# Batch 0's ctx rounding, column adds and one split moved between VectorE, ScalarE and Pool

### Which function is being tuned?

```python
def block(x, ctx, g_xattn, g_ffn):                 # x: 2 x 512 x 1024, ctx: 2 x 1024 x 1024, float32
    def fake_quant(v, s, z):
        return (clip(round(v / s + z), 0, 255) - z) * s
    x = x + tanh(g_xattn) * matmul(fake_quant(layernorm(x)), fake_quant(ctx))
    y = layernorm(x)
    gate = softmax(y @ W_gate.T)                   # 8 experts
    thr = sigmoid(y @ W_thr + b_thr) * 0.125
    w = where(gate >= thr, gate - thr, 0)
    w = w / sum(w)                                 # a sum of 0 is taken as 1
    moe = einsum(y @ A_w, w, B_w) * 2              # 8 experts of rank 16
    return x + tanh(g_ffn) * (y @ W_base.T + b_base + moe)
```

### What does the change do?

- Pool, instead of VectorE, turns the bytes of batch 0's ctx chunks 2, 4 and 6 into bf16. Chunk 2 stands ahead of Pool's constants and of tile 3's coefficients.
- All eight column adds of batch 0 are Pool's; for the half tiles listed in `cols_first` the column is added ahead of the product, so that the product waits for Pool.
- The bound of weight tile 0 goes from VectorE to ScalarE, behind A's. VectorE's reduction over group 0 comes after product (0, 0, 1) instead of before it.
- The low half of tile 1's natural-order operand goes from VectorE to Pool. VectorE's bound of weight tile 5 comes later.
- Four of the seven weight halves that TensorE flipped inside tile 0's first piece go into its second piece, and the bounds of group 2 are flipped and spread later.
- The first-layernorm statistics of batch 1's first three tiles, and their coefficients on Pool, come after tile 0 is finished, so that Pool's bias add of tile 0 stands ahead of them.
- In tiles 1 to 7 the flip of `hw` and the first two `moe` pieces come two blocks later in the third piece.

```diff
--- before.py
+++ after.py
@@ -96,8 +96,8 @@
     turn_of = {key: n // NS + 1 for n, key in enumerate(chunks)}
 
 
-    act_bounds = [("A", 0), ("W", 1), ("W", 2), ("W", 3), ("W", 4), ("W", 6), ("W", 7)]
-    dve_bounds = [("W", 0), ("gates", 0), ("W", 5)]
+    act_bounds = [("A", 0), ("W", 0), ("W", 1), ("W", 2), ("W", 3), ("W", 4), ("W", 6), ("W", 7)]
+    dve_bounds = [("gates", 0), ("W", 5)]
     bound_column = {("A", 0): 0, ("gates", 0): 1}
     bound_column.update({("W", o): 5 + o for o in range(O // P)})
 
@@ -110,7 +110,7 @@
         if t == A1_AFTER:
             flips += [("cols", 1, 0), ("cols", 1, 1)]
         if t == 0:
-            flips += late[3:5] + [("bounds", 2)] + late[5:12]
+            flips += late[3:6] + [("bounds", 2)] + late[6:12]
         flips += [("hw", t, 0)]
         if t == 0:
             flips += late[12:]
@@ -145,9 +145,10 @@
     split_no = {key: n for n, key in enumerate(split_keys)}
 
 
-    col_adds = [(0, 0, 1), (0, 1, 1), (0, 0, 2), (0, 0, 3), (0, 1, 2), (0, 1, 3)]
+    col_adds = [(0, 0, 0), (0, 0, 1), (0, 0, 2), (0, 0, 3), (0, 1, 0), (0, 1, 1), (0, 1, 2), (0, 1, 3)]
     col_adds += [(1, 0, 0), (1, 0, 1), (1, 0, 2), (1, 1, 0), (1, 1, 1), (1, 1, 2), (1, 0, 3), (1, 1, 3)]
-    own_col_adds = [(0, 0, 0), (0, 1, 0)]
+    pool_ctx = [2, 4, 6]
+    cols_first = [(0, 0, 0), (0, 0, 1), (0, 1, 0), (0, 1, 1), (0, 1, 2), (0, 1, 3)]
 
 
 
@@ -239,6 +240,7 @@
         q1_ready = sem("q1_ready")
         ctx_affine = sem("ctx_affine")
         q2_ready = sem("q2_ready")
+        q2_pooled = sem("q2_pooled")
         flipped = sem("flipped")
         flip_hi = sem("flip_hi")
         col_added = sem("col_added")
@@ -381,6 +383,12 @@
         def arrived(eng, key):
             eng.wait_ge(slot_loaded[slot_of[key]], 16 * turn_of[key])
 
+        def rounded(eng, c):
+            if c in pool_ctx:
+                eng.wait_ge(q2_pooled, pool_ctx.index(c) + 1)
+            else:
+                eng.wait_ge(q2_ready, c + 1 - sum(1 for n in pool_ctx if n < c))
+
         def split_views(key):
             kind, n, i = key
             src = bank[flip_bank_of[key]]
@@ -483,12 +491,19 @@
                     link(nc.gpsimd.tensor_tensor(scale, ve, mhalf[:, :], ALU.pow))
                     nc.gpsimd.tensor_tensor(bias, c, scale, ALU.mult).then_inc(coefs[i], 1)
 
+            def round_ctx(c):
+                h, k2 = c // CPH, c % CPH
+                pool.wait_ge(ctx_affine, c + 1)
+                nc.gpsimd.tensor_scalar(q2[:, 2 * k2:2 * k2 + 2, h * H:(h + 1) * H],
+                                        q2u[:, c % NU, :].rearrange("p (k n) -> p k n", k=2),
+                                        -CENTRE, 0.0, ALU.add, ALU.add).then_inc(q2_pooled, 1)
+
             n_add = [0]
 
             def sum_k(c):
 
                 b, h, k2 = c // CPB, c % CPB // CPH, c % CPH
-                pool.wait_ge(q2_ready, c + 1)
+                rounded(pool, c)
                 tiles = [q2[:, 2 * k2 + i, h * H:(h + 1) * H] for i in range(2)]
                 if k2 == 0:
                     nc.gpsimd.tensor_tensor(colacc[:, h, :], tiles[0], tiles[1], ALU.add).then_inc(col_added, 1)
@@ -504,12 +519,18 @@
                 pool.wait_ge(q1_affine, (batch + 1) * MT)
                 for b, h, m in [c for c in col_adds if c[0] == batch]:
                     pool.wait_ge(cols_scaled, col_sums.index(("cols", b, h)) + 1)
-                    if h == 0 or b:
+                    if (b, h, m) not in cols_first:
                         pool.wait_ge(x1_part, (b * NH + h) * MT + m + 1)
                     part = xs[:, b * MT + m, h * H:(h + 1) * H]
                     nc.gpsimd.tensor_tensor(part, part, colbc[:, h * H:(h + 1) * H], ALU.add).then_inc(cols_added, 1)
-                    if (b, h, m) in ((0, 0, 2), (1, 1, 1)):
+                    if (b, h, m) in ((0, 1, 1), (1, 1, 1)):
                         ln_coefs(1, b * MT)
+
+            def natural_lo(t):
+                pool.wait_ge(ln_ready, t + 1)
+                pool.wait_ge(nat_hi, t)
+                nc.gpsimd.tensor_tensor(nat[:, t % 2, 1, :], work[:, t % NW, :], nat[:, t % 2, 0, :],
+                                        ALU.subtract).then_inc(nat_lo, 1)
 
             def add_bias(t):
                 pool.wait_ge(row_added, t + 1)
@@ -517,15 +538,17 @@
 
             for m in range(MT - 1):
                 ln_coefs(0, m)
-            mark_rows()
+            round_ctx(2)
             constants()
             ln_coefs(0, MT - 1)
+            round_ctx(4)
+            mark_rows()
+            round_ctx(6)
             add_columns(0)
             ln_coefs(1, 1)
             unscaling()
+            natural_lo(1)
             ln_coefs(1, 2)
-            ln_coefs(0, MT)
-            ln_coefs(0, MT + 1)
             pool.wait_ge(bias_scaled, 1)
             for t in range(T):
                 if t == A1_AFTER:
@@ -535,7 +558,8 @@
                 add_bias(t)
                 if t == 0:
                     ln_coefs(1, 3)
-                    ln_coefs(0, MT + 2)
+                    for m in range(3):
+                        ln_coefs(0, MT + m)
                 if t + 2 == A1_AFTER:
                     ln_coefs(0, MT + 3)
                     for c in range(CPB, CPB + 4):
@@ -563,7 +587,7 @@
                 arrived(act, ("ctx", c))
                 s = home(("ctx", c))
                 if c >= NU:
-                    act.wait_ge(q2_ready, c - NU + 1)
+                    rounded(act, c - NU)
                 nc.scalar.activation(q2u[:, c % NU, :], s, ACT.Identity, bias=Z2, scale=R2).then_inc(ctx_affine, 1)
 
             def add_row_term(t):
@@ -656,6 +680,7 @@
                 affine_ctx(c)
             scale_columns(0, 0)
             bound(("A", 0))
+            bound(("W", 0))
             bound(("W", 1))
             bound(("W", 2))
             bound(("W", 3))
@@ -670,10 +695,10 @@
             for key in [("ln", 0, 0), ("ln", 0, 1)] + late[:3]:
                 split_hi(key)
             bound(("W", 7))
-            for key in late[3:7]:
+            for key in late[3:6]:
                 split_hi(key)
             normalise(1)
-            for key in late[7:10]:
+            for key in late[6:8]:
                 split_hi(key)
             for t in range(T):
                 if t + 1 == MT:
@@ -681,17 +706,17 @@
                 if t == 0:
 
                     arrived(act, ("B", 0))
-                    act.wait_ge(cols_added, NH * MT - len(own_col_adds))
+                    act.wait_ge(cols_added, NH * MT)
                     act.wait_ge(x1_part, NH * MT)
                     act.wait_ge(unscale_ready, 1)
                     nc.scalar.activation(colbc[:, :].rearrange("p (j e r) -> p e j r", j=8, e=E),
                                          ring[:, slot_of["B", 0], :].rearrange("p (e j r) -> p e j r", e=E, j=8),
                                          ACT.Identity, scale=b_scale[:, 0:1]).then_inc(b_regrouped, 1)
                 gate_exps(t)
+                if t == 0:
+                    for key in late[8:12]:
+                        split_hi(key)
                 add_row_term(t)
-                if t == 0:
-                    for key in late[10:12]:
-                        split_hi(key)
                 if t + 1 == A1_AFTER:
                     affine_ctx(CPB + 5)
                 split_hi(("hw", t, 0))
@@ -747,8 +772,7 @@
                     dve.wait_ge(x_loaded[t], 16)
                 else:
                     dve.wait_ge(x1_part, (b * NH + h) * MT + m + 1)
-                    if (b, h, m) not in own_col_adds:
-                        dve.wait_ge(cols_added, col_adds.index((b, h, m)) + 1)
+                    dve.wait_ge(cols_added, col_adds.index((b, h, m)) + 1)
                 nc.vector.bn_stats(st[:, t, h, :], xs[:, t, h * H:(h + 1) * H]).then_inc(dve_step, 1)
                 n_step[0] += 1
 
@@ -804,19 +828,11 @@
                 if n == 0:
                     dve.wait_ge(s_const, 1)
                 dve.wait_ge(prod_ready, n + 1)
-                if h and not b and (b, h, m) not in own_col_adds:
+                if (b, h, m) in cols_first:
                     dve.wait_ge(cols_added, col_adds.index((b, h, m)) + 1)
                 part = xs[:, b * MT + m, h * H:(h + 1) * H]
                 nc.vector.scalar_tensor_tensor(out=part, in0=bank[prod_bank(h, m)][:, :], scalar=CA, in1=part,
                                                op0=ALU.mult, op1=ALU.add).then_inc(x1_part, 1)
-
-            def add_column(b, h, m):
-
-                dve.wait_ge(cols_scaled, col_sums.index(("cols", b, h)) + 1)
-                if h == 0:
-                    dve.wait_ge(x1_part, b * NH * MT + m + 1)
-                part = xs[:, b * MT + m, h * H:(h + 1) * H]
-                link(nc.vector.tensor_tensor(part, part, colbc[:, h * H:(h + 1) * H], ALU.add))
 
             def split_lo(key):
                 dve.wait_ge(flip_hi, split_no[key] + 1)
@@ -945,27 +961,21 @@
             round_q1(2)
             ln_moments(0, 3, (1,))
```

(52 more changed lines are left out.)

### What does the profiler show before the change?

The page is one execution under the profiler, slowest core; times in us unless marked ns, Lnnn a source line. Parts: engine busy times, 40 slices in busy tenths (PEclk is TensorE's granted clock), DMA queues, the critical chain, the costliest instruction groups (busy, mean ns, idle before and its releaser), DMA issues.

```text
span 186.2 us, 2933 instructions
## 1 busy us (share of the span) xinstructions
PE 166.3 (89%) x1031; PEld 103.1 (55%) x1037; DVE 123.8 (67%) x295; ACT 89.8 (48%) x127; POOL 78.0 (42%) x111
## 2 busy tenths in 40 slices
PE   4789899797689999699987999979979999999993
PEld 4664446455555665375553445546546566566562
DVE  1889588999847898789899856468364235313303
ACT  2398895789297797356871010545054242300300
POOL 3566005660310128537869999803631050050140
PEclk9999999999879999999999999999999999999999
DMA  6999999999809000623528300050080900801103
GB/s 222 323 400 387 381 412 409 357 394 387 299 0 116 0 0 0 176 55 68 125 89 165 121 0 0 0 113 4 0 221 4 226 7 6 219 0 65 51 0 113
DMA packets 28542, 27.52 MB, mean 148 GB/s; under 512 B 19815, under 2 KB 21095, under 8 KB 28528
## 3 DMA queue, kind: packets, MB, share of 16 engines
q1 hardware_dynamic: 28514, 27.34, 46.9%
q10 hardware_dynamic: 14, 0.00, 0.0%
HBM read 18.42 MB, written 4.19 MB: 121 GB/s over the span
## 4 chain that ended last, share of the span: by engine, by line
PE 37%; DVE 32%; issue 8%; ACT 7%; DMA 7%; POOL 6%; SPq 1%; DVEq 0%; ACTq 0%; POOLq 0%
PE bank L1232 8%; PE bank L1234 8%; PE bank L1233 8%; PE bank L1091 7%; DVE st L752 6%; DMA ring<-in_ctx_dram 5%; DVE WTl L826 5%; DVE nat L882 3%; DVE xs L810 3%; POOL xs L516 2%; DVE xs L925 2%; DVE q L778 2%; DMA q1T<-q 2%; POOL xs L510 1%; ACT work L615 1%
## 5 line engine op out<-in xcount | busy, mean ns | idle before, releaser
L1232 PE MATMUL bank<-WTh,lnT 128*128 128x384 f16 (+3 forms) x192 | 63.4, 330 | 0.8 <-DVE lnT L829 0.6
L1234 PE MATMUL bank<-WTh,lnT 128*128 128x384 f16 (+3 forms) x192 | 63.3, 329 | 0.0
L1233 PE MATMUL bank<-WTl,lnT 128*128 128x384 f16 (+3 forms) x192 | 63.1, 329 | 0.0
L516 POOL TENSOR_TENSOR xs<-xs,tb 128x1024 f32<-128x1024 f32 x8 | 18.8, 2354 | 38.1 <-ACT xs L576 38.1
L1091 PE MATMUL bank<-q,q1T 128*128 128x512 bf16 x123 | 29.5, 379 | 1.4 <-DMA q1T<-q 0.9
L1232 PEld LDWEIGHTS bank<-WTh,lnT 128*128 128x128 f16 x192 | 19.1, 99 | 14.4 <-issue 2.2
L1234 PEld LDWEIGHTS bank<-WTh,lnT 128*128 128x128 f16 x192 | 18.8, 98 | 12.8 <-issue 0.3
L1233 PEld LDWEIGHTS bank<-WTl,lnT 128*128 128x128 f16 x192 | 18.9, 99 | 11.2
L752 DVE BATCH_NORM_STATS2 st<-xs 128x6 f32<-128x512 f32 x32 | 20.9, 681 | 5.4 <-DMA xs<-in_x_dram 4.5
L510 POOL TENSOR_TENSOR xs<-xs,colbc 128x512 f32<-128x512 f32 x14 | 17.8, 1301 | 11.0 <-DVE xs L810 8.9
L925 DVE SCALAR_TENSOR_TENSOR xs<-bank,out_scale,xs 128x384 f32<-128x384 f32 (+2 forms) x25 | 13.0, 554 | 13.0 <-PE bank L1258 9.3
(11 more groups left out here) (124 smaller groups left out, 223.6 us busy)
## 6 DMA issues: line engine op xcount, KB each, us to landing
ring<-in_ctx_dram SPq DMA_DIRECT2D x16, 512.0 KB, 10.9
xs<-in_x_dram SPq DMA_DIRECT2D x8, 512.0 KB, 7.4
ring<-in_L_ffn_W_base_dram SPq DMA_DIRECT2D x8, 512.0 KB, 12.7
out_dram<-xs SPq DMA_DIRECT2D x7, 512.0 KB, 2.9
ring<-in_L_ffn_A_w_dram SPq DMA_DIRECT2D x1, 512.0 KB, 12.4
ring<-in_L_ffn_B_w_dram SPq DMA_DIRECT2D x1, 512.0 KB, 16.2
tb<-in_L_ffn_b_base_dram SPq DMA_DIRECT2D x1, 512.0 KB, 15.4
out_dram<-xs SPq DMA_DIRECT2D x2, 128.0 KB, 1.9
```

The costliest lines, as they stand in the source:

```text
L516: nc.gpsimd.tensor_tensor(xs[:, t, :], xs[:, t, :], tb[:, :], ALU.add).then_inc(xb_ready, 1)
L1232: mm(o, hi, wh, start=(k == 0), stop=False, skip_group_check=True)
L1233: mm(o, hi, wl, start=False, stop=False, skip_group_check=True)
L1234: ins = mm(o, lo, wh, start=False, stop=(k == KT - 1), skip_group_check=True)
```

### How long did it take before?

| what | value |
|---|---|
| median of 3 executions | 188.57 us (187.24 to 188.84) |
| the profiled execution: time, span | 188.16 us, 186.2 us |
| TensorE / VectorE / ScalarE / Pool busy | 89% / 67% / 48% / 42% |
| VectorE busy in 30 to 40 us, 40 to 50 us | 9.79 us, 9.77 us |
| Pool busy in 20 to 30 us, 30 to 40 us, 40 to 50 us | 1.27 us, 7.08 us, 1.04 us |
| TensorE busy in 40 to 50, 50 to 60, 60 to 70, 70 to 80 us | 7.48, 8.78, 9.82, 8.14 us |
| granted TensorE clock in 50 to 60 us, in the other stretches of 10 us | 0.84, 0.99 to 1.00 |
| `round_ctx`, 128x1024 bytes to bf16 on VectorE | 0.97 us mean of 16 |
| column add of 128x512 f32 on Pool | 1.30 us mean of 14 |
| add of two 128x1024 f32 tiles on Pool | 2.35 us mean of 8 |
| coefficients of tile 3's first layernorm on Pool | start at 17.12 us |

### Faster or slower?

New time over old: 1.0349, so slower.

The changed kernel took 194.84 us, the median of 4 executions (193.84 to 195.59), against 188.45 us for the kernel before in the same comparison (187.24 to 188.84). The ratio is 1.0349, with a 95% interval of 1.0303 to 1.0395: 6.4 us slower.

What follows compares the result with a forecast made beforehand. It took VectorE as nearly full up to 50 us, then TensorE as setting the pace. Costs of 2.5 us less gains of 2.5, 1.5, 0.5 and 0.5 gave -2.5 us, half expected lost: 187.3 us, range 184.3 to 190.8 us.

Steps and rivals of the forecast that it cites:

- The price of a rounding on Pool: Chunk 2's rounding ahead of Pool's constants: 1.2 to 2.4 us, estimated from a half-size column add of 1.27 us.
- The delay of tile 3's coefficients: Chunk 2 ahead of Pool's constants delays tile 3's coefficients, which are in the chain, by 0.2 to 1.4 us.
- Product (0, 0, 1) waiting for two column adds behind product (0, 0, 0): Larger cost, holding group 0's reduction and TensorE's flip: about 2.5 us; counted as 2.5 us together with the coefficients' delay.
- Gains on VectorE: Two column adds gone and weight tile 5's bound passed before the first layernorm split: about 2.5 us together.
- Gains in tile 0 and later: Tile 0's stalls shrink by 1.5 us, the 1.22 us split leaves VectorE (0.5 us), the bias add runs earlier (0.5 us).
- The way to slower that it named: Waiting for Pool's columns holds product tiles and scales in the first stage, 4 us; TensorE returns only 1.5 us: 191 us.

Runs made afterwards that it cites:

- the reordering alone: The changed kernel with ctx chunks 2, 4 and 6 rounded by VectorE again, every other move kept: 188.64 us against 188.43 us, ratio 1.0009.

### Why the prediction missed

**The main cause.** Pool needs 3.65 us to turn one ctx chunk from bytes into bf16 (as written here, with two additions), where VectorE needs 0.68 us (with one), and one of the three chunks, chunk 2, was put ahead of the constants and coefficients without which tile 3, the last tile of batch 0, cannot be converted. That one chunk is enough: with chunk 2 alone left on Pool the kernel was slower by a ratio of 1.0347 (1.0271 to 1.0423), against 1.0349 (1.0303 to 1.0395) for the whole change; with all three back on VectorE, and every other move of the change kept, the ratio was 1.0009 (0.9974 to 1.0043). The profiled executions of these two variants show the way. With chunk 2 on Pool tile 3 reaches TensorE 4.1 us later, of which 0.5 us were lost before chunk 2; TensorE idles 3.6 us instead of 0.7 us and restarts at half its clock, which adds 1.6 us; a slower rounding of chunk 7 on VectorE adds 0.4 us. So the first matmul of stage 2 is 6.1 us late. TensorE and VectorE win next to nothing back: against the kernel before, the changed kernel is 7.05 us late at that matmul (50.72 instead of 43.67 us) and still 6.64 us at batch 1's first product (107.42 instead of 100.78 us). What chunk 2 would cost on Pool behind the coefficients was not run: the place and the price were not taken apart.

Point by point:

- **The price of a rounding on Pool, predicted 1.2 to 2.4 us.** This term failed. It was sized from a column add of half the elements (1.27 us), as if operations on Pool cost alike per element. Measured: 3.63 to 3.71 us; 2.77 to 2.99 us when written with one arithmetic operation instead of two. The Trainium skill, GPSIMD Engine Reference, section 4.1, puts elementwise work on VectorE, with GPSIMD about 2 times slower for two inputs and about line rate for one. On the choice of engine the trace agrees; for this one-input conversion it does not agree with line rate, since even with one operation, as on VectorE, 2.77 to 2.99 us against 0.68 us is a factor of 4.1 to 4.4, and with two operations 5.4.
- **The delay of tile 3's coefficients, predicted 0.2 to 1.4 us.** Right place, wrong size: 3.9 us on ScalarE (19.21 to 23.12 us). The prediction took the constant at 15.88 us for the first and subtracted the 1.03 us of idle time before it. But chunk 2's bytes came from ScalarE only at that same time, so the idle time hid nothing; and four more small constants, which used to run in Pool's spare time from 13.55 us on, now stood behind the rounding, about 0.9 us (19.53 to 20.43 us). The coefficients themselves then took 0.7 us less than before.
- **TensorE's clock was not in the sum.** The prediction treated a late operand as a shift. A gap of 3.6 us in TensorE's work also cost the clock: the granted clock was 0.50 in 25.6 to 28.0 us with chunk 2 alone on Pool and 1.00 in the same stretch without it. The Trainium skill, TensorE: Matmul & The Clock Gate, Part 1, "What's actually happening", names 1.2 GHz for an idle engine and 2.4 GHz for a busy one; these two rows agree.
- **Product (0, 0, 1) waiting for two column adds behind product (0, 0, 0), predicted 2.5 us.** This was a misreading of the diff: both half tiles are in the list of columns added ahead of their products, so Pool starts both as soon as ScalarE has scaled the columns. In the reordering alone the product waited 0.57 us and the flip of bounds was 0.76 us late, not 2.5 us. That wait becomes long when Pool is late itself: with chunks 4 and 6 alone on Pool the columns were held until 28.50 us, TensorE idled 2.92 us, and the kernel took 192.51 us (ratio 1.0210, 1.0135 to 1.0286). In the whole change it is nearly hidden behind chunk 2: the first matmul of stage 2 came 0.6 us later with three chunks on Pool than with chunk 2 alone.
- **Gains on VectorE, predicted 2.5 us.** With the reordering alone VectorE did lose work (busy 8.03 instead of 9.79 us in 30 to 40 us), but the time became waiting, 1.9 us of it for Pool's column before product (0, 1, 0). From the first flip of bounds to the first `combined` the reordering took 15.33 us instead of 15.74 us: 0.4 us gained, and the 0.76 us ahead of it lost.
- **Gains in tile 0 and later, predicted 2.5 us in three terms.** They came to nothing that the end could see. With the reordering alone the stall of 1.85 us was 1.70 us and that of 1.22 us became 1.66 us. Tile 0's bias add started at 64.95 us instead of 71.37 us, but batch 1's coefficients now came after it: ScalarE waited 3.07 us for the first of them, worked on the byte conversion of batch 1 until 76.8 us and only then took tile 1's gates, so `hw` was flipped at 79.12 us in both kernels. Batch 1's first product started at 100.78 us in both.
- **The forecast's direction.** The forecast was 187.3 us, 0.7% faster, with 184.3 to 190.8 us as the range and faster by over 1% as the likeliest outcome (0.39); the time was 194.84 us. The way to slower that it named, Pool's columns holding the product tiles for 191 us, had the right engine; but its columns were to be late through their own length, and they were late behind the roundings. It lacked both the real length of a rounding and the clock. It also took TensorE for full from 57 us on, though in the kernel before TensorE was busy 8.14 of the 10 us from 70 to 80 us.

### What carries over to other kernels?

Before moving an operation to Pool, find its price for the very form, types and number of operations: here a byte-to-bf16 conversion cost about 4 times VectorE's, and 5.4 times as it was written, while an add of the same number of f32 elements in two inputs cost 2.35 us. An engine that looks empty by its busy share (Pool had 1.27 us of work in 20 to 30 us) may still be a link in the chain by its few tiny instructions, and what is put ahead of them is added to the chain. Behind them is not free either: the two roundings that stood behind the coefficients held Pool's next work, the column adds, and cost 2.1% when they were alone. And two delays that meet at the same place do not add up: take each out alone before saying which one sets the time, and count a gap in TensorE's work together with the clock that it can cost afterwards.

### What did the runs show of the hardware?

- A tensor_scalar of 128x1024 bytes to bf16 on Pool: 3.65 us with two operations, 2.77 to 2.99 us with one; on VectorE, with one, 0.68 us undisturbed. Why a one-input conversion is dearer on Pool than a two-input f32 add of the same size (2.35 us) was not tried.
- After gaps of 3.61 and 2.92 us without work TensorE resumed with matmuls at the half clock: six products in 2.71 us instead of 1.46 us, four in 1.91 us instead of 1.03 us. After a stall of 1.70 us in tile 0 the clock fell in some executions and not in others: the granted clock in 56 to 62 us was 1.00 in the changed kernel, and 0.72 both with the one-operation rounding and with chunks 4 and 6 alone on Pool, where the stretch up to tile 1's `hw` took 1.65 us longer (36.76 and 36.74 against 35.09 us).
- VectorE was hardly touched by Pool's conversions (0.68 to 0.82 us for its own roundings beside them). Beside Pool's two-input column adds either side can be the one that is held. VectorE's rounding of chunk 7 took 1.80 us in the changed kernel and 1.74 us with chunk 2 alone on Pool, and had begun just after an add, by 0.02 and 0.09 us, which kept its 1.27 and 1.28 us. With the reordering alone it began 0.01 us before an add and took 0.68 us, and the add took 1.80 us:

```profile
31.39 1.80 DVE L812 TENSOR_SCALAR q<-q2u 128x1024 bf16<-128x1024 uint8 x1
```

```profile
25.81 0.68 DVE L809 TENSOR_SCALAR q<-q2u 128x1024 bf16<-128x1024 uint8 x1
```

```profile
25.82 1.80 POOL L525 TENSOR_TENSOR xs<-xs,colbc 128x512 f32<-128x512 f32 x1
```

That the one that starts first holds the other is inferred from these three overlaps in time alone.
